# The vector engine's routing steps of a decoder layer moved to other parts of the batch loop: the first three groups over four, four and three turns, the last steps of the others two parts later

## The chip, the cores and the metric

One core of one Trainium2 chip. The metric is the device time of one launch, in microseconds, as the median of several runs. The engines are named as in the profile: PE (TensorE, matrix multiplies), DVE (VectorE), ACT (ScalarE), POOL (GpSimd), SP (SyncE, which only issues transfers).

## The reference, cut to what matters

Three residual blocks with layer norms over x of 32 batches x 112 rows x 256: self-attention, a differential cross-attention over 375 context rows (16 heads, each with two softmaxes), and a mixture of 8 experts of which each row takes two. The change touches only the choice of the experts:

```python
scores = x @ gate_w.T                                   # [3584, 8]
vals, idx = top_k(scores, 2)
mask1 = (m1 - scores) / maximum(abs(scores), m1) > 2 * jitter_eps
mult1 = softmax(where(mask1, -inf, scores))[idx[:, 0]]
mask2, p2, mult2: the same for the second choice, the first one left out
out[row] = sum over the two experts of mult * (silu(x @ w1.T) * (x @ w3.T)) @ w2.T
```

Each row is then put by expert: its place is the expert's region plus the number of earlier rows that took the same expert.

## The kernel before, in words

Four phases follow each other: `front` (self-attention and the projections of the context), `cross` (cross-attention, layer norm, gate, routing), `experts` and `finish`. All work of this change is in `cross`.

`cross` runs over turns c, one batch a turn, and every turn has PARTS = 24 parts e (8 groups of heads x 3 chunks of the 375 context rows). Each engine has its own program, written out in that order, and nothing reorders it at run time; semaphores tie the engines together. In part e of turn c

- PE computes the scores of batch c (L1306), in parts with e % 3 != 1 also two products for the row maxima of batch c+1 (`maxima`, L1316), in parts with e % 3 == 1 the weighted sums (`weigh`, L1332), and at a few parts a step of an earlier batch (`STEP_AT`: for example `out1` at part 8, `heads` at 12, `proj` at 16, `out0` at 20, `row0` at 14, `turn` at 1);
- ACT takes the exponentials of the scores (L1014), one a part, and copies of the steps;
- DVE reduces the maxima's banks, in the same parts as PE makes them, 0, 2, 3, 5, 6, 8, ... 23 (L1201, 16 a turn). At part 9 and part 21 it normalises a half of the heads (`normalise`, L1076 to L1089), at part 17 it adds the residual and takes its statistics (L1216, L1218), at part 18 their sum (L1205). At the end of a part it does the routing step that falls there (`route`).

The maxima's bank has two buffers: the products of one such part wait until the reduce of the part before the last has ended. PE's step `heads` at part 12 waits for the `normalise` of part 9.

**Routing.** The batches are routed in groups (`ROUTE_GROUPS`: 0-7, 8-15, 16-23, 24-27, 28-29, 30-31; group n ends at batch `hi`). For each group DVE does steps 2 to 21 (find the first and second choice, their gaps and weights; step 13 makes `both`, step 17 needs ACT's `ex`), then PE counts the rows before each (`rank`, at part RANK_AT = 6 of turn hi + `rank_turn(n)`), then DVE does four more steps in parts 6 to 9 of that turn, which end with the rows' places `slot_i`. `route_step(n, turn, e)` tells which step stands in which part; turn 1 is c = hi + 1. Before the change: groups 0 and 1 begin at part 8 of turn 1 and take every second part up to part 22 of turn 2, and have their rank in turn 3; groups 2 to 5 begin at part 7 of turn 1 and take every part, through part 2 of turn 2, with the rank at part 6 of that same turn. Most steps are one small instruction on 112 x 64 elements (fewer in the small groups), steps 16 to 18 are on both choices at once.

POOL, in its loop for turn c, adds `x_bias` (L960), waits for DVE's statistics (part 18), makes four tiny numbers for the layer norm (L965 to L971), and then splits a piece of the experts' weights for the last phase: three times a TENSOR_SCALAR (L943), a CAST (L947) and a TENSOR_TENSOR (L949), the store (L953). Once a group has its places, the loop also issues the scatters of its rows (`scatter`, L934, two for each batch): `batches_to_scatter` gives it two batches a turn from the rank's turn on. ACT's exponential for the routing (`ex`, L1042) stands at part 16 of turn 1, for groups 0 and 1 at part 7 of turn 2.

Of the kernel before, what the change touches and what calls it, by code (L numbers as in the profile page):

```python
# [25 lines left out]
B, T, D = 32, 112, 256  # L26
# [44 lines left out]
def wait(eng, sem, value):  # L71

    if not isinstance(value, int) or value > 0:
        eng.wait_ge(sem, value)
# [586 lines left out]
PARTS = GROUPS * CHUNKS  # L661
# [7 lines left out]
RANK_AT = 6  # L669
ROUTE_FROM, WEIGH_AT, PLACE_FROM = 7, 16, PARTS + 6  # L670
SLOW_GROUPS = 2
SLOW_FROM, SLOW_WEIGH_AT = 8, PARTS + 7
LAMBDA_AT = ((0, 4), (0, 5), (0, 6))
# [19 lines left out]
def ended_group(c):  # L693

    for n, (lo, hi) in enumerate(ROUTE_GROUPS):
        if hi == c:
            return n
    return None


def rank_turn(n):

    return 3 if n < SLOW_GROUPS else 2


def group_to_rank(c):

    for n, (lo, hi) in enumerate(ROUTE_GROUPS):
        if c == hi + rank_turn(n):
            return n  # L710
    return None


def route_step(n, turn, e):

    at = e + PARTS * (turn - 1)
    place_from = PLACE_FROM + PARTS * (rank_turn(n) - 2)
    if at >= place_from:
        return at - place_from + PARTS + 5
    if n >= SLOW_GROUPS:  # L720
        return at - ROUTE_FROM + 2
    step = (at - SLOW_FROM) // 2 + 2
    return step if (at - SLOW_FROM) % 2 == 0 and step <= 21 else None


def batches_to_scatter(c):

    for n, (lo, hi) in enumerate(ROUTE_GROUPS):
        start = lo + 2 * (c - hi - rank_turn(n))
        if c >= hi + rank_turn(n) and start < hi:  # L730
            return n, range(start, min(start + 2, hi))
    return None, ()


def cross(nc, a, cross_k, cross_q, cross_v, x1, w_halves, routed, acc, rows, table_i, table_f, w, kst, qst, ident, first_rows, last_query, before):
# [6 lines left out]
    with ExitStack() as ctx:  # L742
# [90 lines left out]
        pieces = 3  # L833
# [10 lines left out]
        with nc.Block() as block:  # L844
# [53 lines left out]
            def _(pool):  # L898
# [56 lines left out]
                for c in range(first, last):  # L955
# [17 lines left out]
                    if on(c + 2):  # L973
                        split_weights(c + 2, n, ready)
                    for at in range(pieces if on(c + 2) else 0, 4):
                        scatter(n, ready, at)
# [4 lines left out]
            def _(act):  # L981
# [26 lines left out]
                for c in range(first, last):  # L1008
                    for e in range(PARTS):
# [18 lines left out]
                        for name in ("turn", "row1", "score", "heads", "row0"):  # L1028
                            at, lag = READ_AT[name]
                            if at == e and on(c + lag):  # L1030
                                step_read(c + lag, name)
                        n = ended_group(c - 1)
                        slow = ended_group(c - 2)
                        if slow is not None and slow < SLOW_GROUPS and e == SLOW_WEIGH_AT - PARTS:
                            n, weighs = slow, True
                        else:
                            weighs = e == WEIGH_AT and n is not None and n >= SLOW_GROUPS
                        if weighs:
                            size = ROUTE_GROUPS[n][1] - ROUTE_GROUPS[n][0]
                            wait(act, gap_ready, n + 1)  # L1040
                            wait(act, route_ops, ROUTE_OPS * n)
                            nc.scalar.activation(ex[:, :, 0:size], gap[:, :, 0:size], ACT.Exp, scale=-1.0).then_inc(ex_ready, 1)  # L1042
# [6 lines left out]
            def _(dve):  # L1049
# [140 lines left out]
                for c in range(first, last):  # L1190
                    for e in range(PARTS):
# [18 lines left out]
                        if e == READ_AT["proj"][0] and on(c - 1):  # L1210
# [7 lines left out]
                            nc.vector.bn_stats(stats[:, p], r[:, p]).then_inc(stats_ready, 1)  # L1218
                        for turn in (1, 2, 3):
                            n = ended_group(c - turn)  # L1220
                            if n is not None and turn <= rank_turn(n):
                                route(n, route_step(n, turn, e))
# [74 lines left out]
            def _(pe):  # L1297
# [82 lines left out]
                def rank(n):  # L1380
# [3 lines left out]
                    if n == 0:  # L1384
                        pe.wait_ge(route_consts, 12)
                    wait(pe, read["row1"], min(hi + rank_turn(n) + 1, B))
                    wait(pe, read["score"], min(hi + rank_turn(n) - 1, B))
                    wait(pe, both_ready, n + 1)
# [375 lines left out]
```

## Time and profile before

| | |
|---|---|
| median of 3 runs | 1743.3 us (1742.9 to 1744.48) |
| the profiled execution | 1730.2 us, its span 1728.4 us |
| PE busy | 1559.6 us, 90% of the span |
| DVE busy | 1121.5 us, 65% |
| ACT busy | 907.4 us, 52% |
| POOL busy | 758.6 us, 44% |
| `cross`, first scores to last scatters | about 453 to 1155 us |

A page like this is read in shares first, then by stage (in `cross` PE is busy for about 57 of every 60 us). The timeline of one engine lists its instructions by start; a bracket says how long the engine sat idle before and who ended the wait. Rows that follow on an engine with less than the first one's length between their starts are pipelined, so a small DVE instruction of 0.2 us moves the next one by about 0.13 us.

### The profile page before, as it was taken

How to read it: one execution, taken by the hardware profiler on the slowest of the kernel's cores; microseconds unless marked ns; L12 is line 12 of the kernel's file. 1: busy time of each engine (PE TensorE's matmuls, PEld its weight loads, DVE VectorE, ACT ScalarE, POOL GpSimd, SP SyncE). 2: the span in 40 equal slices, each digit the busy share in tenths (PEclk: the TensorE clock that was granted, in tenths of full speed). 3: DMA queues.
4: the chain of work that ended last, by engine and by line, in shares of the span. 5: the costliest groups of instructions: out<-in, count | busy, mean ns of one | idle time of the engine just before them, and what ended most of it. 6: DMA issues, size and time to landing. Idle time of an engine off the chain costs nothing. (4 is left out here: it accounts for less than half of the span.)

```text
span 1728.4 us, 46425 instructions
## 1 busy us (share of the span) xinstructions
PE 1559.6 (90%) x17664; PEld 1186.3 (69%) x17664; DVE 1121.5 (65%) x2617; ACT 907.4 (52%) x2175; POOL 758.6 (44%) x916
## 2 busy tenths in 40 slices
PE   3899999996899999999999999839999999999991
PEld 2577777774466666666666666528898898898891
DVE  5566666664788889888988888644544444444443
ACT  2345445444377776777667666614444444444444
POOL 7334344332576666687578567531121111112112
PEclk9999999999699999999999999859999999999996
DMA  6666666763556555566556555157767767767745
GB/s 172 196 185 183 193 180 189 189 169 69 142 169 163 142 141 143 153 168 169 143 145 184 143 146 166 47 168 291 271 211 268 272 211 269 271 208 269 274 128 179
DMA packets 205509, 318.93 MB, mean 185 GB/s; under 512 B 61000, under 2 KB 174056, under 8 KB 205288
## 3 DMA queue, kind: packets, MB, share of 16 engines
q1 hardware_dynamic: 180648, 248.48, 47.8%
q0 software_dynamic: 21504, 66.19, 12.9%
q8 instruction: 141, 2.31, 0.5%
q10 hardware_dynamic: 3136, 1.30, 0.3%
q14 instruction: 80, 0.66, 0.1%
HBM read 224.52 MB, written 91.03 MB: 183 GB/s over the span
## 5 line engine op out<-in xcount | busy, mean ns | idle before, releaser
L1201 DVE TENSOR_REDUCE cross_mx<-cross_bank_max 112x2 f32<-112x750 f32 x512 | 460.8, 931 | 105.4 <-PE cross_bank_max L1316 103.0
L1014 ACT ACTIVATE cross_probs<-cross_bank_score 125x448 f32<-125x448 f32 x768 | 409.6, 545 | 217.0 <-PE cross_bank_score L1306 192.2
L1491 POOL DMA_INDIRECT acc<-experts_y,experts_dest_i x64 | 98.9, 1546 | 440.3 <-ACT experts_y L1528 370.8
L1306 PE MATMUL cross_bank_score<-cqst,ckst 97*125 97x448 f16 x768 | 285.0, 372 | 4.1 <-DMA cqst<-cross_neg_mx 2.1
L1568 DVE TENSOR_TENSOR experts_hid<-experts_bank_h,experts_gated 128x256 f32<-128x256 f32 (+1 forms) x288 | 113.5, 394 | 259.7 <-ACT experts_gated L1517 256.6
L1316 PE MATMUL cross_bank_max<-ckst,cqst 96*112 96x375 f16 x1024 | 259.3, 336 | 16.6 <-DVE cross_mx L1201 7.3
L1600 PE MATMUL experts_bank_h<-experts_x_hi,experts_w_more 128*128 128x256 f16 (+1 forms) x1536 | 234.0, 264 | 0.0
L1332 PE MATMUL cross_bank_out<-cross_probs,cross_val 125*32 125x112 f32 x6144 | 202.3, 265 | 0.1
L1600 PE MATMUL experts_bank_h<-experts_x_lo,experts_w_more 128*128 128x256 f16 (+1 forms) x768 | 196.3, 264 | 0.0
L1517 ACT ACTIVATE experts_gated<-experts_bank_h 128x256 f32<-128x256 f32 (+1 forms) x288 | 103.7, 360 | 164.9 <-PE experts_bank_h L1600 161.3
L1332 PEld LDWEIGHTS cross_bank_out<-cross_probs,cross_val 125*32 125x32 f32 x6144 | 139.8, 110 | 66.3 <-issue 47.9
L1316 PEld LDWEIGHTS cross_bank_max<-ckst,cqst 96*112 96x112 f16 x1024 | 128.6, 134 | 81.3 <-DVE cross_mx L1201 45.1
L1600 PEld LDWEIGHTS experts_bank_h<-experts_x_hi,experts_w_more 128*128 128x128 f16 x1536 | 145.2, 98 | 14.4
L943 POOL TENSOR_SCALAR cross_ew_big<-cross_ew 128x512 f32<-128x512 f32 x96 | 144.3, 1503 | 17.6 <-DMA w_halves<-cross_ew_half 12.8
L1306 PEld LDWEIGHTS cross_bank_score<-cqst,ckst 97*125 97x125 f16 x768 | 104.0, 136 | 64.8 <-ACT cross_probs L1014 38.3
L398 ACT ACTIVATE front_probs<-front_bank_score 112x448 f32<-112x448 f32 x128 | 68.8, 537 | 112.9 <-PE front_bank_score L556 112.9
L1509 ACT ACTIVATE experts_h_hi<-experts_hid 128x256 f16<-128x256 f32 (+1 forms) x288 | 111.2, 386 | 16.6 <-DVE experts_hid L1568 16.5
L1612 PE MATMUL experts_bank_y<-experts_w_more,experts_h_hi 128*128 128x256 f16 x704 | 117.2, 273 | 0.3
L1542 DVE TENSOR_TENSOR experts_h_lo<-experts_hid,experts_h_hi 128x256 f16<-128x256 f32 (+1 forms) x288 | 111.4, 387 | 5.6 <-ACT experts_h_hi L1509 3.9
L949 POOL TENSOR_TENSOR cross_ew_half<-cross_ew_big,cross_ew_half 128x512 f16<-128x512 f32 x96 | 111.1, 1157 | 8.2
L1600 PE MATMUL experts_bank_h<-experts_x_hi,w 128*128 128x256 f16 (+1 forms) x768 | 109.7, 258 | 1.4 <-DVE experts_x_lo L1536 1.4
L360 POOL TENSOR_TENSOR front_small<-front_mv,front_power 112x1 f32<-112x1 f32 x32 | 6.2, 192 | 207.2 <-DVE front_mv L484 207.2
(241 smaller groups left out, 3128.8 us busy)
## 6 DMA issues: line engine op xcount, KB each, us to landing
experts_w_more<-w_halves SPq DMA_DIRECT2D x24, 3072.0 KB, 12.1
w<-w_halves SPq DMA_DIRECT2D x12, 3072.0 KB, 12.6
cross_ew<-in_experts POOLq DMA_DIRECT2D x32, 768.0 KB, 6.8
w_halves<-cross_ew_half POOLq DMA_DIRECT2D x32, 768.0 KB, 7.2
ckst<-cross_k SPq DMA_DIRECT2D x96, 187.5 KB
cross_v<-front_v SPq DMA_DIRECT2D x24, 531.2 KB
cross_val<-cross_v SPq DMA_DIRECT2D x32, 398.4 KB
front_src<-in_ctx_t SPq DMA_DIRECT2D x24, 500.0 KB, 9.0
```

What stands on the lines that cost most here:

```text
L943: pool.tensor_scalar(ew_big[:, cols], ew[:, cols], WSCALE, None, ALU.mult).then_inc(ew_big_ready, 1)
L949: pool.tensor_tensor(ew_half[:, 1, cols], ew_big[:, cols], ew_half[:, 0, cols], ALU.subtract).then_inc(ew_ready, 1)
L1014: nc.scalar.activation(probs[:, e % PROBS], bank_score[e % 2][0:SC, 0:4 * T], ACT.Exp, scale=CROSS_SCALE).then_inc(probs_ready, 1)
L1201: nc.vector.tensor_reduce(mx[:, b % nb, 2 * n:2 * n + 2], bank_max[n % 2][0:T, :, 0:S], AX.X, ALU.max).then_inc(max_read, 1)
L1306: nc.tensor.matmul(bank_score[e % 2][0:SC, 0:pair_w], kst[:, p, g, k * SC:(k + 1) * SC], qst[:, p, g, :], start=True, stop=True).then_inc( ...
L1316: last = nc.tensor.matmul(bank_max[n % 2][0:T, i, 0:S], qst[0:STACK, p, u // 4, (u % 4) * T:(u % 4 + 1) * T], kst[0:STACK, p, u // 4, :], ...
L1332: last = nc.tensor.matmul(bank_out[32 * i:32 * i + 32, at * T:(at + 1) * T], val[:, p, col:col + 32], probs[:, e % PROBS, i * T:(i + 1) * ...
L1509: nc.scalar.activation(h_hi[:, p, f, 0:n], hid[:, f % 2, 0:n], ACT.Copy).then_inc(h_hi_ready, 1)
L1542: nc.vector.tensor_tensor(h_lo[:, p, f, 0:n], hid[:, f % 2, 0:n], h_hi[:, p, f, 0:n], ALU.subtract).then_inc(h_ready, 1)
L1568: nc.vector.tensor_tensor(hid[:, f % 2, 0:n], bank_h[f % 4][:, BLOCK:BLOCK + n], gated[:, f % 2, 0:n], ALU.mult).then_inc(hid_ready, 1)
L1600: last = nc.tensor.matmul(bank_h[f % 4][:, mat * BLOCK:mat * BLOCK + n], w13(j, wh, mat, k, f), xt[:, p, k, 0:n], start=at == 0, stop=at = ...
L1612: last = nc.tensor.matmul(bank_y[i][:, 0:D], ht[:, p, f, i * 128:(i + 1) * 128], w2(j, wh, f), start=f == 0 and at == 0, stop=end)
```

## The change: what it does

Groups 0 and 1 have their rank in turn 4, group 2 in turn 3, groups 3 to 5 in turn 2 as before (`RANK_TURN`). The 20 steps of groups 0 to 2 are spread evenly over those parts, from part 7 of turn 1 to part 5 of the rank's turn, that are in `FREE_PARTS` (0 to 8 and 12 to 16). For groups 0 and 1 this gives parts 7, 12, 14, 16 of turn 1, parts 1, 3, 5, 7, 12, 14, 16 of turn 2, the same parts of turn 3, and 1 and 3 of turn 4; for group 2 parts 7, 8, 12, 14, 15, 16, then 1, 2, 3, 5, 6, 7, 12, 13, 14, 16, then 0, 1, 3, 4. Groups 3 to 5 keep steps 2 to 15 at parts 7 to 20; steps 16 to 21 move from part 21 on to part 23 on. ACT's `ex` of groups 0 to 2 moves with step 13. Group 2's scatters go three batches a turn instead of two, from one turn later on, so that they end in the same turn as before.

```diff
+RANK_TURN = (4, 4, 3, 2, 2, 2)
+SCATTERED_A_TURN = (2, 2, 3, 2, 2, 2)
+FREE_PARTS = tuple(range(0, 9)) + tuple(range(12, 17))
+STEPS = 20
...
+def route_parts(n):
+
+    turns = RANK_TURN[n]
+    if turns == 2:
+        return [ROUTE_FROM + k + (2 if k >= 14 else 0) for k in range(STEPS)]
+    last = PARTS * (turns - 1) + RANK_AT
+    free = [p for p in range(ROUTE_FROM, last) if p % PARTS in FREE_PARTS]
+    return [free[k * len(free) // STEPS] for k in range(STEPS)]
...
+    return WEIGH_AT if RANK_TURN[n] == 2 else route_parts(n)[11]
...
-        start = lo + 2 * (c - hi - rank_turn(n))
-        if c >= hi + rank_turn(n) and start < hi:
-            return n, range(start, min(start + 2, hi))
+        many = SCATTERED_A_TURN[n]
+        start = lo + many * (c - hi - RANK_TURN[n])
+        if c >= hi + RANK_TURN[n] and start < hi:
+            return n, range(start, min(start + many, hi))
```

DVE's order from part 21 of turn 9 to part 5 of turn 10, group 0. `cross_mx` are the reduces of the maxima, the other names are routing steps. Before:

```order
L1131 TENSOR_TENSOR cross_gap<-cross_best,cross_second 112x64
L1132 TENSOR_TENSOR cross_equal<-cross_best,cross_second 112x64
L1201 TENSOR_REDUCE cross_mx<-cross_bank_max 112x2 x2
L1135 TENSOR_TENSOR cross_pick<-cross_equal,cross_prio 112x64
L1201 TENSOR_REDUCE cross_mx<-cross_bank_max 112x2
L1138 TENSOR_REDUCE cross_top<-cross_pick 112x8
L1201 TENSOR_REDUCE cross_mx<-cross_bank_max 112x2
L1141 TENSOR_TENSOR cross_onehot<-cross_pick,cross_top 112x64
L1201 TENSOR_REDUCE cross_mx<-cross_bank_max 112x2 x2
```

The same place now, through part 9 of turn 10 (lines are 8 higher in the changed kernel):

```order
L1209 TENSOR_REDUCE cross_mx<-cross_bank_max 112x2 x2
L1129 TENSOR_TENSOR cross_onehot<-cross_pick,cross_top 112x64
L1209 TENSOR_REDUCE cross_mx<-cross_bank_max 112x2 x2
L1132 SCALAR_TENSOR_TENSOR cross_second<-cross_onehot,cross_score 112x64
L1209 TENSOR_REDUCE cross_mx<-cross_bank_max 112x2
L1136 TENSOR_REDUCE cross_best<-cross_second 112x8
L1209 TENSOR_REDUCE cross_mx<-cross_bank_max 112x2
L1139 TENSOR_TENSOR cross_gap<-cross_best,cross_second 112x64
L1140 TENSOR_TENSOR cross_equal<-cross_best,cross_second 112x64
L1209 TENSOR_REDUCE cross_mx<-cross_bank_max 112x2 x2
```

What stood between part 18 and the reduce of part 0 is gone from there; the steps stand behind the reduces of parts 0, 3, 5 and 6.

DVE's order from part 21 of turn 29 to part 3 of turn 30, group 3. Before:

```order
L1089 TENSOR_TENSOR cross_heads<-cross_bank_step,cross_prod 112x128
L1155 SCALAR_TENSOR_TENSOR cross_keep<-cross_factor,cross_gap 112x2x32
L1160 TENSOR_TENSOR cross_picked<-cross_ex,cross_keep 112x2x32
L1201 TENSOR_REDUCE cross_mx<-cross_bank_max 112x2
L1163 TENSOR_REDUCE cross_den<-cross_picked 112x2x4
L1201 TENSOR_REDUCE cross_mx<-cross_bank_max 112x2
L1167 RECIPROCAL rows<-cross_den 112x4 x2
L1169 TENSOR_TENSOR cross_named<-cross_onehot,cross_expert 112x32
L1201 TENSOR_REDUCE cross_mx<-cross_bank_max 112x2
```

Now:

```order
L1097 TENSOR_TENSOR cross_heads<-cross_bank_step,cross_prod 112x128
L1209 TENSOR_REDUCE cross_mx<-cross_bank_max 112x2
L1163 SCALAR_TENSOR_TENSOR cross_keep<-cross_factor,cross_gap 112x2x32
L1209 TENSOR_REDUCE cross_mx<-cross_bank_max 112x2
L1168 TENSOR_TENSOR cross_picked<-cross_ex,cross_keep 112x2x32
L1171 TENSOR_REDUCE cross_den<-cross_picked 112x2x4
L1209 TENSOR_REDUCE cross_mx<-cross_bank_max 112x2
L1175 RECIPROCAL rows<-cross_den 112x4 x2
L1209 TENSOR_REDUCE cross_mx<-cross_bank_max 112x2
```

The reduce of part 23 now comes ahead of both wide steps, that of part 0 ahead of the second.

POOL's order at the end of its loops for turns 27 and 28, group 2. Before:

```order
L949 TENSOR_TENSOR cross_ew_half<-cross_ew_big,cross_ew_half 128x512
L934 DMA routed<-rows,cross_slot_i 30976x260
L953 DMA w_halves<-cross_ew_half 128x3072
L934 DMA routed<-rows,cross_slot_i 30976x260
L960 TENSOR_TENSOR cross_x_bias<-cross_x_in,cross_b_out 112x256
```

Now:

```order
L960 TENSOR_TENSOR cross_ew_half<-cross_ew_big,cross_ew_half 128x512
L945 DMA routed<-rows,cross_slot_i 30976x260
L964 DMA w_halves<-cross_ew_half 128x3072
L945 DMA routed<-rows,cross_slot_i 30976x260 x3
L971 TENSOR_TENSOR cross_x_bias<-cross_x_in,cross_b_out 112x256
```

Two more scatters stand ahead of `x_bias` and of the layer norm's numbers in these two loops.

## Rows read from the trace of the kernel before

**Rows 1.** The page: busy time, share of the span and instructions of each engine.

```profile
PE 1559.6 (90%) x17664; PEld 1186.3 (69%) x17664; DVE 1121.5 (65%) x2617; ACT 907.4 (52%) x2175; POOL 758.6 (44%) x916
```

**Rows 2.** Timeline of DVE, once a turn: start us, length us, instruction.

```profile
655.78 0.43 DVE L1218 BATCH_NORM_STATS2 cross_stats<-cross_r 112x6 f32<-112x256 f32 x1
...
699.92 0.43 DVE L1218 BATCH_NORM_STATS2 cross_stats<-cross_r 112x6 f32<-112x256 f32 x1
...
823.87 0.43 DVE L1218 BATCH_NORM_STATS2 cross_stats<-cross_r 112x6 f32<-112x256 f32 x1
...
867.82 0.43 DVE L1218 BATCH_NORM_STATS2 cross_stats<-cross_r 112x6 f32<-112x256 f32 x1
...
971.09 0.43 DVE L1218 BATCH_NORM_STATS2 cross_stats<-cross_r 112x6 f32<-112x256 f32 x1
...
1016.35 0.43 DVE L1218 BATCH_NORM_STATS2 cross_stats<-cross_r 112x6 f32<-112x256 f32 x1
...
1057.65 0.43 DVE L1218 BATCH_NORM_STATS2 cross_stats<-cross_r 112x6 f32<-112x256 f32 x1
...
1079.49 0.43 DVE L1218 BATCH_NORM_STATS2 cross_stats<-cross_r 112x6 f32<-112x256 f32 x1
...
1107.06 0.43 DVE L1218 BATCH_NORM_STATS2 cross_stats<-cross_r 112x6 f32<-112x256 f32 x1
```

**Rows 3.** Timeline of DVE in turn 14, without routing: idle before in brackets.

```profile
749.90 1.80 DVE L1201 TENSOR_REDUCE cross_mx<-cross_bank_max 112x2 f32<-112x750 f32 x2 [0.99 <-PE cross_bank_max L1316]
752.33 1.89 DVE L1201 TENSOR_REDUCE cross_mx<-cross_bank_max 112x2 f32<-112x750 f32 x2 [0.62 <-PE cross_bank_max L1316]
...
757.49 1.78 DVE L1201 TENSOR_REDUCE cross_mx<-cross_bank_max 112x2 f32<-112x750 f32 x2 [0.43 <-PE cross_bank_max L1316]
760.58 0.94 DVE L1201 TENSOR_REDUCE cross_mx<-cross_bank_max 112x2 f32<-112x750 f32 x1 [1.31 <-PE cross_bank_max L1316]
```

**Rows 4.** Timelines of PE in turns 10 and 11: holes, and the rank.

```profile
661.92 0.53 PE L1316 MATMUL cross_bank_max<-ckst,cqst 96*112 96x375 f16 x2 [0.64 <-DVE cross_mx L1201]
...
686.82 0.48 PE L1316 MATMUL cross_bank_max<-ckst,cqst 96*112 96x375 f16 x2
...
688.49 0.38 PE L1306 MATMUL cross_bank_score<-cqst,ckst 97*125 97x448 f16 x1
```

**Rows 5.** Timelines of DVE and POOL: a routing step beside POOL's instructions.

```profile
662.64 0.20 DVE L1135 TENSOR_TENSOR cross_pick<-cross_equal,cross_prio 112x64 f32<-112x64 f32 x1
...
662.15 1.49 POOL L943 TENSOR_SCALAR cross_ew_big<-cross_ew 128x512 f32<-128x512 f32 x1
...
664.59 1.05 DVE L1141 TENSOR_TENSOR cross_onehot<-cross_pick,cross_top 112x64 f32<-112x64 f32 x1
...
664.40 1.16 POOL L949 TENSOR_TENSOR cross_ew_half<-cross_ew_big,cross_ew_half 128x512 f16<-128x512 f32 x1
...
983.27 0.65 DVE L1112 TENSOR_TENSOR cross_equal<-cross_best,cross_score 112x64 f32<-112x64 f32 x1
```

**Rows 6.** Timelines of DVE, POOL and PE where turn 29 becomes turn 30.

```profile
1084.12 0.56 DVE L1155 SCALAR_TENSOR_TENSOR cross_keep<-cross_factor,cross_gap 112x64 f32<-112x64 f32 x1
...
1084.71 1.21 DVE L1160 TENSOR_TENSOR cross_picked<-cross_ex,cross_keep 112x64 f32<-112x64 f32 x1
...
1083.98 0.61 POOL L947 CAST cross_ew_half<-cross_ew_big 128x512 f16<-128x512 f32 x1
...
1084.68 1.16 POOL L949 TENSOR_TENSOR cross_ew_half<-cross_ew_big,cross_ew_half 128x512 f16<-128x512 f32 x1
...
1086.82 0.53 PE L1316 MATMUL cross_bank_max<-ckst,cqst 96*112 96x375 f16 x2 [1.68 <-DVE cross_mx L1201]
```

**Rows 7.** Busy time by stretch behind it: busy us of each engine, granted clock, DMA.

```profile
1087.60:1097.80 10.20, 9.89 (x79) 6.75 (x80) 5.69 (x14) 3.44 (x8) 9.24 (x10) 0.50 0.15 50
```

**Rows 8.** Timeline of POOL: the wait that ends a loop with four scatters, and one scatter.

```profile
722.14 0.19 POOL L965 TENSOR_TENSOR cross_small<-cross_mv,cross_power 112x1 f32<-112x1 f32 x1 [1.73 <-DVE cross_mv L1205]
...
1112.71 0.94 POOL L934 DMA_INDIRECT routed<-rows,cross_slot_i  x1 [0.31 <-issue]
```

## What the prediction says, and how it gets there

> **What bounds the kernel now.** I read the page first, then DVE's timeline once a turn, then inside single turns, then PE's and POOL's timelines where a turn is long. PE is busy for 90% of the span, DVE for 65% [rows 1]. So DVE costs time only where a reduce comes so late that PE's next products for the maxima find no free bank.
>
> The statistics of DVE stand once in every turn, so their distances are the turns' lengths. From 699.92 to 823.87 there are six turns without routing: 20.66 us each [rows 2]. The turns with routing are longer. Group 0's two long turns take 44.14 us, 2.8 over plain ones; group 1's take 43.95, 2.6 over; group 2's take 45.26, 3.9 over; group 3's first takes 21.84, 1.2 over, and its second 27.57, 6.9 over [rows 2]. That is 17.4 us in all, and nothing else of the routing of these groups can be won.
>
> Where does a plain turn have room? DVE idles 0.99 us before the reduce of part 5, 0.62 before that of part 8, 0.43 before that of part 14 and 1.31 before that of part 17: 3.35 us [rows 3]. From part 17 through part 3 it has none, since the residual, its statistics and a normalisation stand there. A step put there pushes the reduce of part 0 by its own length, and PE's products of part 3 need that reduce: a hole of 0.64 us in turn 10 [rows 4]. A step put behind that reduce, in parts 1 to 7, eats the 0.99 and 0.62; one in parts 12 to 16 eats the 0.43 and 1.31.
>
> **The change, part by part.**
>
> Groups 0 and 1, turns 2 and 3. Each turn now holds seven steps in parts 1, 3, 5, 7, 12, 14 and 16. A step moves DVE by 0.13 us (0.2 for a wide one), so some 0.6 us stand against 1.61 of idle in the first stretch and 0.5 against 1.74 in the second. What can spoil this is a longer step: the TENSOR_TENSOR of 664.59 took 1.05 us, until POOL's TENSOR_TENSOR of 664.40 ended at 665.56; another at 662.64 took 0.20 us in the middle of POOL's TENSOR_SCALAR [rows 5]. So POOL's CAST and TENSOR_TENSOR hold DVE up, its TENSOR_SCALAR does not. Turn 10 begins at about 660.0. That TENSOR_TENSOR is over 5.6 us later, the one before it about 3.3 us earlier (1.49 + 0.61 + 1.16 for a round of POOL's split [rows 5, 6]), so at 2.3. The steps at parts 1, 3 and 5 come at 1.7, 3.9 and 5.3: holds of about 0.5, 0.4 and 0.3 us, inside the 1.61. Part 7 comes under a TENSOR_SCALAR, parts 12 to 16 when POOL has finished, since no scatters run in these turns. I take 0.2 us of loss a group.
>
> The Trainium skill, "SBUF — State Buffer", section "SBUF: two separate sides", says that a VectorE instruction with two SBUF inputs and a GpSimd one that reads SBUF exclude each other for the whole instruction. By that rule the TENSOR_SCALAR would hold the steps too; the row at 662.64 speaks against it, and the sum does not use it.
>
> The rank stays. In turn 11 PE's maxima start at 686.82, end 0.48 later, and the next scores start at 688.49 [rows 4]: 1.2 us by that, up to 1.35 since scores usually start before the maxima have drained. I take 1.3 in each group, moved but not removed. Group 0: 2.8 - 1.3 - 0.2 = **1.3 us** won; group 1: 2.6 - 1.3 - 0.1 = **1.2 us**.
>
> Group 2. Its pair at part 8 stays there, with the same phase of POOL, since no scatters run in turn 25 in either kernel; one of the pair takes 0.65 us [rows 5], and as it stands ahead of the normalisation of part 9, for which PE's step at part 12 waits, it keeps costing about 0.7. The other 18 steps go into the idle stretches; the rank costs 1.3 in turn 27. 3.9 - 1.3 - 0.7 = **1.9 us** won. Bounds: 1.2 if half of the steps are held, 2.6 if the pair is hidden too.
>
> Scatters. Two more in POOL's loops for turns 27 and 28, each 0.94 us and 0.31 of issue: 2.5 us against the 1.73 that POOL waits at the end of a loop [rows 8]. POOL starts its next chain 0.75 us late in turn 28 and, since turn 29 is long itself, some 0.3 to 0.7 late in turn 29. ACT takes the chain's result at part 23, five parts after the sum, 4.3 us at 0.86 a part; the chain's own four small instructions leave more than 0.75 of that, so I cost the lateness at nothing, bound 0 to 0.7 us. What it does move is where POOL's CAST and TENSOR_TENSOR fall in turn 29, for group 3.
>
> Group 3, turn 29. Steps 2 to 15 stay, and only POOL's phase differs. 1.2 before; I take 0.9, between 0.6 and 1.5: **0.3 us** won.
>
> Group 3, turn 30. Before, the two wide steps stand between the normalisation and the reduce of part 23. The first is held by a CAST (0.56 us), the second by a TENSOR_TENSOR (1.21 us, to 1085.9), and PE sits 1.68 us before the products that need this reduce [rows 6]. Right behind it the granted clock is 0.50, which is 1.2 of 2.4 GHz, for 10.2 us in which PE is busy for 9.89 [rows 7]. Of the 6.9 us over, 1.7 is the wait, 1.3 the rank, and 3.9 is left for the clock; half of the 9.89 would be 4.9, the upper bound. Now the reduce of part 23 is ahead of both, that of part 0 between them. The first wide step comes at about 1085.0, when the TENSOR_TENSOR runs to 1085.84 or, with POOL 0.3 us later, in the gap ahead of it. The reduce of part 0 then ends between 1086.0 and 1086.8, and PE, which stood ready at 1085.14 (1086.82 less 1.68) for the products ahead, wants it about 0.7 us behind that: holes of 0.2 to 1.1 us, together 0.9 at my value. That wins **0.8 us** by itself. The longest hole that no fall of the clock follows in these turns is 0.64 [rows 4], the one that it follows is 1.68 [rows 6]. Mine is nearer to the first, so the clock should stay at 1.00: **3.9 us** more.
>
> Groups 4 and 5 have no maxima beside them; two parts more there are worth nothing.
>
> Sum, against the profiled execution: 1.3 + 1.2 + 1.9 + 0.3 + 0.8 + 3.9 = 9.4 us of its 1730.2. The median is 13.1 us above that execution, and what makes it so no view shows. I carry the difference over unchanged: 1743.3 - 9.4 = 1733.9 us.
>
> **Rivals.**
>
> A: the clock gives nothing. Either a hole of about 1.1 us is still long enough, or the timed runs never had the fall at turn 30 (one execution is profiled). The 13.1 us speak for some doubt. For the forecast speaks that the three runs lie within 1.6 us, less than the 3.9 that a fall which comes and goes would make. Then 5.5 us are won: 1737.8 us.
>
> B: the steps are held longer than I count, because POOL's TENSOR_SCALAR holds some of them as well, or the phases drift. Of the steps at part 7 and part 2, one in each turn would wait for up to 1.49 us [rows 5], 0.4 to 0.7 beyond the idle: about 2.5 us over the five turns. With A's clock 3.0 are won: 1740.3 us. 662.64 speaks against it. This is what the skill's rule above would give.
>
> C: slower. The six scatters push POOL so far that the layer norm's numbers reach PE's step `turn` late, in turns 28 and 29. It decides once POOL is late by more than the chain's spare, which no row shows and which I put at 1 us or more; a PE hole like the 1.68 [rows 6] in both turns is 3.4 us, and each may bring a half clock of 3.9: 11.2 - 5.5 = 5.7 us slower, 1749.0 us. My 0.75 and 0.3 to 0.7 us speak against it, though not by much.
>
> D: the steps do not land in the idle stretches at all, since a plain turn's phase is not that of a turn with routing, and the gains are halved and the clock gives nothing: (9.4 - 3.9) / 2 = 2.8 us, 1740.5 us.
>
> **How the numbers follow.** Forecast 0.50, A 0.27, B 0.08, D 0.10, C 0.05. About 0.2%, 3.5 us, is what a measurement of this kernel can tell. Faster by more: the forecast, A without the tail in which a rank or a hold costs more (0.25), half of B and a little of D: 0.80. Within: the rest of A, B and D, 0.15. Slower: 0.05. The range runs from 1731.0 (the clock worth 4.9 and group 2's pair hidden, with the rest at its better ends) to 1740.0 (between B and A): it leaves out C, D and half of B.
>
> **What would show it.** In the profile after: turns 9 to 11 and 17 to 19 at 20.7 us, turns 12, 20 and 27 at about 22.0; turn 25 at about 21.3 and turn 26 plain; DVE idle no longer all of 0.99 and 0.62 in the routing turns. PE's wait near the start of turn 30 under 1.1 us and no clock of 0.50 before turn 31; turn 30 near 22.8 us. A wait of POOL for `mv` that is gone in turns 28 and 29, without a wait of ACT's normalisation there. I am wrong if the long turns are only moved, if the clock falls in another turn, or if PE waits for DVE in parts 5 to 9 of turns 10, 11, 18, 19 and 26.

## The result, and the profile after

The changed kernel takes 1736.0 us (median of 15 runs, 1731.35 to 1740.79) against 1742.9 us for the kernel before (15 runs, 1737.53 to 1748.33). The ratio is 0.996, with a 95% interval from 0.9948 to 0.9971. So 6.9 us were won, 0.4%. The prediction was 1733.9 us, with a range from 1731.0 to 1740.0. The time alone does not tell the forecast from its rival A: 1736.0 lies 2.1 us from the one and 1.8 us from the other (1737.8). The traces have to.

The profiled execution of the changed kernel took 1738.59 us, which is 8.4 us *more* than the one of the kernel before (1730.2). Both are true: a kernel can be faster by its times and slower by one pair of traces. So the traces are read here place by place.

The lengths of the turns come from the statistics of DVE, as in [rows 2]. Timeline of DVE of the kernel after, once a turn (start us, length us, instruction):

```profile
660.19 0.43 DVE L1226 BATCH_NORM_STATS2 cross_stats<-cross_r 112x6 f32<-112x256 f32 x1
...
723.77 0.43 DVE L1226 BATCH_NORM_STATS2 cross_stats<-cross_r 112x6 f32<-112x256 f32 x1
744.42 0.43 DVE L1226 BATCH_NORM_STATS2 cross_stats<-cross_r 112x6 f32<-112x256 f32 x1
...
827.05 0.43 DVE L1226 BATCH_NORM_STATS2 cross_stats<-cross_r 112x6 f32<-112x256 f32 x1
...
890.45 0.43 DVE L1226 BATCH_NORM_STATS2 cross_stats<-cross_r 112x6 f32<-112x256 f32 x1
...
973.07 0.43 DVE L1226 BATCH_NORM_STATS2 cross_stats<-cross_r 112x6 f32<-112x256 f32 x1
...
1037.12 0.43 DVE L1226 BATCH_NORM_STATS2 cross_stats<-cross_r 112x6 f32<-112x256 f32 x1
1057.78 0.43 DVE L1226 BATCH_NORM_STATS2 cross_stats<-cross_r 112x6 f32<-112x256 f32 x1
1081.95 0.43 DVE L1226 BATCH_NORM_STATS2 cross_stats<-cross_r 112x6 f32<-112x256 f32 x1
1104.41 0.43 DVE L1226 BATCH_NORM_STATS2 cross_stats<-cross_r 112x6 f32<-112x256 f32 x1
```

A plain turn is still 20.65 us (723.77 to 744.42). Everything over 20.66 a turn is a cost, and it can be set beside the sum of the prediction:

| place | over plain, before [rows 2] | over plain, after | won | predicted |
|---|---|---|---|---|
| group 0 (after: three turns, 63.58 us) | 2.82 | 1.60 | 1.2 | 1.3 |
| group 1 (after: three turns, 63.40 us) | 2.63 | 1.42 | 1.2 | 1.2 |
| group 2 (after: three turns, 64.05 us) | 3.94 | 2.07 | 1.9 | 1.9 |
| end of turn 28, and turn 29 | 1.18 | 3.51 | -2.3 | 0.3 |
| turn 30 | 6.91 | 1.80 | 5.1 | 4.7 |
| sum | 17.5 | 10.4 | 7.1 | 9.4 |

Four terms of five came out within 0.4 us, and one has the wrong sign. The sum of 7.1 agrees with the times, 6.9 (5.1 to 9.1 by the interval).

Timeline of DVE of the kernel after, in turn 10, where four steps in a turn stood before and seven now (idle before in brackets):

```profile
666.10 0.50 DVE L1129 TENSOR_TENSOR cross_onehot<-cross_pick,cross_top 112x64 f32<-112x64 f32 x1
...
671.28 1.89 DVE L1209 TENSOR_REDUCE cross_mx<-cross_bank_max 112x2 f32<-112x750 f32 x2 [0.24 <-PE cross_bank_max L1324]
...
676.45 0.94 DVE L1209 TENSOR_REDUCE cross_mx<-cross_bank_max 112x2 f32<-112x750 f32 x1 [0.30 <-PE cross_bank_max L1324]
```

The idle of 0.99 us in [rows 3] is gone, eaten by steps like the first row's, which POOL holds to 0.50 us, and the 0.62 is down to 0.24, but some is left in each stretch. So the turn stays plain: the 1.35 us over it are gone, and the rank's 1.5 us stand where they were predicted, in turn 12 (701.62 to 723.77 was 22.15 us).

Turn 30, PE's wait and the stretch behind it. Timeline of DVE and POOL, then PE, then busy time by stretch (from:to, length, busy us of PE, PEld, DVE, ACT and POOL, granted clock, DMA share, GB/s) of the kernel after:

```profile
1087.42 0.95 DVE L1163 SCALAR_TENSOR_TENSOR cross_keep<-cross_factor,cross_gap 112x64 f32<-112x64 f32 x1
1088.29 0.93 DVE L1209 TENSOR_REDUCE cross_mx<-cross_bank_max 112x2 f32<-112x750 f32 x1
...
1087.13 1.16 POOL L960 TENSOR_TENSOR cross_ew_half<-cross_ew_big,cross_ew_half 128x512 f16<-128x512 f32 x1
...
1089.27 0.53 PE L1324 MATMUL cross_bank_max<-ckst,cqst 96*112 96x375 f16 x2 [1.00 <-DVE cross_mx L1209]
...
1087.50:1097.70 10.20, 8.78 (x116) 5.88 (x115) 9.44 (x23) 6.32 (x15) 9.42 (x9) 1.00 0.09 27
```

The first wide step is held by POOL's TENSOR_TENSOR until 1088.29, as it was expected to be. Only one of the two steps now stands ahead of the reduce of part 0, so PE sits 1.00 us where it sat 1.68 in [rows 6], and the clock that stood at 0.50 in [rows 7] stays at 1.00: 116 matmuls in 10.2 us instead of 79.

And the term that failed. Timelines of ACT, DVE, POOL and PE of the kernel after, where turn 28 becomes turn 29:

```profile
1056.15 1.58 ACT L1025 ACTIVATE cross_probs<-cross_bank_score 125x448 f32<-125x448 f32 x3 [0.36 <-PE cross_bank_score L1314]
1060.20 1.58 ACT L1025 ACTIVATE cross_probs<-cross_bank_score 125x448 f32<-125x448 f32 x3 [2.47 <-PE cross_bank_score L1314]
...
1060.24 1.78 DVE L1209 TENSOR_REDUCE cross_mx<-cross_bank_max 112x2 f32<-112x750 f32 x2 [0.97 <-PE cross_bank_max L1324]
...
1055.82 0.98 POOL L945 DMA_INDIRECT routed<-rows,cross_slot_i  x1 [0.30 <-issue]
1057.10 0.94 POOL L945 DMA_INDIRECT routed<-rows,cross_slot_i  x1 [0.30 <-issue]
1058.35 0.94 POOL L945 DMA_INDIRECT routed<-rows,cross_slot_i  x1 [0.30 <-issue]
...
1057.79 0.40 PE L1314 MATMUL cross_bank_score<-cqst,ckst 97*125 97x448 f16 x1
```

PE made scores at 1057.79, in 0.40 us. ACT, which has nothing else to do, takes them only at 1060.20, 2 us after they were done, and DVE goes on at 1060.24, in the same moment. Neither waits for POOL by the program; both wait for PE. What ends just before is a run of three scatters on POOL without anything between them, from 1055.82 to 1059.29. Before the change no loop with maxima had such a run: its four scatters stood singly, each behind a round of POOL's work on the weights or behind its store.

The same thing, larger, is in turn 31. Timelines of ACT and POOL of the kernel after, and busy time behind them:

```profile
1108.60 0.97 ACT L1025 ACTIVATE cross_probs<-cross_bank_score 125x448 f32<-125x448 f32 x2
1113.29 0.54 ACT L1025 ACTIVATE cross_probs<-cross_bank_score 125x448 f32<-125x448 f32 x1 [3.73 <-remote]
...
1107.51 0.99 POOL L945 DMA_INDIRECT routed<-rows,cross_slot_i  x1 [0.16 <-issue]
...
1111.29 0.94 POOL L945 DMA_INDIRECT routed<-rows,cross_slot_i  x1 [0.30 <-issue]
...
1114.30:1121.10 6.80, 6.53 (x63) 4.61 (x64) 0.43 (x3) 3.46 (x9) 0.00 (x0) 0.50 0.00 1
```

Four scatters, ACT idle for 3.73 us, and behind it the clock at 0.50 for 6.8 us. The kernel before has these four scatters too, as it splits no weights so late. So turn 31 is not a cost of the change, as the second trace of the kernel before shows below.

### The profile page after: what moved, and what is told of

It reads as the page before. It is cut to its first block and busy times, and to the rows that moved or that the text cites. A ratio compares the mean times of both kernels' runs of the same rounds, so it can differ in the third digit from the quotient of the medians.

```text
span 1736.9 us, 46425 instructions
## 1 busy us (share of the span) xinstructions
PE 1562.7 (90%) x17664; PEld 1189.9 (69%) x17664; DVE 1120.1 (64%) x2617; ACT 905.7 (52%) x2175; POOL 758.0 (44%) x916
```

## Why the two traces seem to say the opposite

**The kernel before, profiled again.** The median of before lies 13.1 us over its profiled execution, and the prediction carried this over unexplained. One more profile of the same kernel was to show what it is.

> The kernel before once more, for a second trace. In the traces of e1 to e4 PE's and ACT's hand-overs stand still for 2 to 4 us in turn 31 beside four scatters in a row; in the first trace of before they do not. Theory S (scatters in a row hold them up, and the first trace was an exception): stalls of 3.4 and 2.7 us in turn 31, none in turns 28 and 29, the wait of 1.68 us and a half clock at turn 30. Rival (e1 to e4 brought them in): turn 31 without stalls again.

It took 1749.45 us (one run). Timeline of ACT in turn 31, PE's wait at the start of turn 30, and busy time of two stretches, of this second trace of the kernel before:

```profile
1124.84 0.54 ACT L1014 ACTIVATE cross_probs<-cross_bank_score 125x448 f32<-125x448 f32 x1 [3.61 <-remote]
...
1095.98 0.53 PE L1316 MATMUL cross_bank_max<-ckst,cqst 96*112 96x375 f16 x2 [1.67 <-DVE cross_mx L1201]
...
500.30:510.50 10.20, 9.91 (x72) 6.51 (x73) 3.76 (x4) 5.41 (x14) 8.90 (x9) 0.50 0.59 120
...
1097.70:1107.90 10.20, 10.08 (x83) 6.82 (x86) 6.04 (x12) 3.52 (x9) 9.22 (x11) 0.50 0.21 77
```

The routing turns repeat the first trace within 0.2 us each: 1.67 us of wait, then the clock at 0.50 for 10.2 us at the start of turn 30. Two other things are new. The stall of 3.6 us in turn 31 is there. From the statistics of turn 30 to the experts' first product (1182.72) it is 66.6 us, against 57.8 in the first trace (1107.06 to 1164.85) and 66.3 in the kernel after (1104.41 to 1170.71). And the clock stands at 0.50 for 10.2 us near 500, in turns 1 and 2, which takes 8.1 us; the kernel after has it too (3.9 + 4.0 = 7.9 us), the first trace of before doesn't. Of the fourteen traces four have it, in a part of the program that no kernel here changes, and PE sits idle for 1.4 to 3.3 us shortly before it or as it begins.

So the two traces add up. After less before is -3.5 up to the start of turn 1 (470.56 and 474.07), +7.9 in turns 1 and 2, -7.1 in the routing turns, +8.5 from turn 31 to the experts' first product, and +2.6 from there to the end: +8.4, as measured. Eleven of the fourteen traces have four unspaced scatters in turn 31; in ten of them ACT takes scores 2.0 to 3.4 us late, and the first trace of before is the eleventh. Why nothing stalled in it is not known. The stall behind the 13.1 us is likely, since nearly every trace has it; how often the timed executions have it, or the fall in turns 1 and 2, no run shows.

## Each part of the change alone

**Groups 0 and 1 only**, on the kernel before:

```diff
-SLOW_GROUPS = 2
+RANK_TURN = (4, 4, 2, 2, 2, 2)
```

(groups 0 and 1 take the parts of the changed kernel, groups 2 to 5 the old ones, two batches of scatters a turn everywhere)

> The kernel before, with only groups 0 and 1 spread over four turns in the free parts; group 2, the last steps of groups 3 to 5 and the scatters as before (two batches a turn). Theory (the steps were in DVE's full stretch and now are in its idle ones): turns 10 and 18 at 20.7 us, turns 9 to 11 and 17 to 19 together 2.6 us shorter beside the rank, so 2.5 us faster than before; turns 28 and 29 as before (20.66 and about 21.8), and the fall of the clock at turn 30 where it was. Rival (the phase of POOL alone decides the holes): the gain is under 1 us.

1739.74 us against 1741.05, ratio 0.9988 [0.9969, 1.0007]: not told from no change by the times. The trace gives the sizes: turns 11 and 19 are 0.11 over plain and 12 and 20 are 1.47 and 1.31, 3.0 in all instead of 5.5, the 2.5 us expected. Its turn 30 is as before (6.93 over).

**Group 2 only**, with its scatters three batches a turn:

```diff
+RANK_TURN = (3, 3, 3, 2, 2, 2)
+SCATTERED_A_TURN = (2, 2, 3, 2, 2, 2)
```

> The kernel before, with only group 2 changed: three turns and its scatters three batches a turn. Theory (holes): turns 25 to 27 together 1.9 us shorter than before. Theory S (three scatters in a row on POOL hold back what PE's and ACT's instructions hand on): a stall of 1 to 3 us in turns 28 and 29, which takes most of it back, so within 1 us of before. Rival (the stalls in the changed kernel's turns 28, 29 and 31 were chance): 1.9 us faster and no stall.

1740.25 us against 1741.05, ratio 0.9988 [0.9969, 1.0007]. Turns 25 and 27 are 0.66 and 1.31 over (3.94 before, so 2.0 won). Turns 28 and 29 are 1.22 and 2.94 over instead of 0 and 1.18, and ACT stands 1.98 us beside finished scores at the end of turn 28 and 1.30 us in turn 29. So group 2's gain is given back by its own scatters: 2.0 won, 3.0 lost.

**The last steps two parts on, only**:

```diff
-        return at - ROUTE_FROM + 2
+        return [ROUTE_FROM + k + (2 if k >= 14 else 0) for k in range(STEPS)]
```

(for groups 3 to 5; the second line stands in the function that lists the parts)

> The kernel before, with only the last steps of groups 3 to 5 two parts later. Theory: PE's wait at the start of turn 30 falls from 1.68 us to under 1.1, the clock stays at 1.00 through turn 30, turn 30 comes to about 22.6 us instead of 27.6 and the kernel is 4 to 5 us faster. Rival (the fall of the clock comes by chance and not with this wait): 0.8 us faster only, and a stretch of half clock at turn 30 or elsewhere in the phase.

1736.64 us against 1741.05, ratio 0.9978 [0.9959, 0.9997]: 4.4 us by the medians, 0.5 to 7.1 by the interval. Busy time of the first 10 us of turn 30 in this kernel, and below it the same stretch where only groups 0 and 1 are moved (shifted by the 2.5 us or so by which that turn starts elsewhere), then PE's waits around it in each (in total, times, longest):

```profile
1087.00:1097.00 10.00, 8.59 (x115) 5.73 (x114) 9.23 (x23) 6.26 (x15) 9.20 (x9) 1.00 0.08 25
...
PE cross_bank_max L1333 <- DVE cross_mx L1218: 1.0, 1, 1.0
```

```profile
1089.50:1099.50 10.00, 9.87 (x79) 6.73 (x80) 5.49 (x13) 3.25 (x8) 9.04 (x10) 0.50 0.14 44
...
PE cross_bank_max L1333 <- DVE cross_mx L1218: 1.9, 2, 1.7
```

Turn 30 is 1.80 over plain instead of 6.91, by this edit alone. A wait of 1.0 us is followed here by no fall of the clock; 1.7 and 0.2 behind it are, in each of the five traces that have them. By its trace, 5.1 of 7.1 us, this edit is the larger part of the whole gain, and it is the shifting of the last six steps by two parts.

The length of a wait does not settle it by itself. Near 495 us the trace with group 2 alone has PE wait 1.58 and then 0.49 us, and the clock stays at 1.00. At the same place the trace of the next kernel (the scatters only) has 1.37 and 0.48 us, and the clock is at 0.50 for 6.8 us behind them.

**The scatters only**: the kernel before with its old routing, and group 2's scatters three batches a turn in the loops for turns 26 and 27:

```diff
+SCATTERED_A_TURN = (2, 2, 3, 2, 2, 2)
```

> The kernel before, with nothing changed but group 2's scatters: six in each of POOL's loops for turns 26 and 27 instead of four, then four. Theory S: every step of DVE stands where it stood, and still a stall of 1.3 to 2 us appears in turns 27 and 28, beside the three scatters in a row behind the store. Rival (the moved steps of group 2 made the stalls): turns 27 and 28 plain.

1742.82 us (one run) against 1741.12. Timelines of ACT and POOL at the end of turn 27 of this kernel:

```profile
1040.78 1.58 ACT L1034 ACTIVATE cross_probs<-cross_bank_score 125x448 f32<-125x448 f32 x3 [2.51 <-PE cross_bank_score L1323]
...
1036.35 0.97 POOL L954 DMA_INDIRECT routed<-rows,cross_slot_i  x1 [0.30 <-issue]
...
1038.87 0.93 POOL L954 DMA_INDIRECT routed<-rows,cross_slot_i  x1 [0.30 <-issue]
```

The same stall, 2.05 us from the end of the scores, with the same three scatters, and another of 1.32 us in turn 28. Turns 27 and 28, plain before, are 1.30 and 0.56 over, and turn 29 is 0.61 instead of 1.18: 1.3 us lost in all. Nothing of the routing has moved there, so the run of scatters is enough for the stalls. The loss is smaller than the 2.3 us of the changed kernel and the 3.0 of group 2 alone, with stalls as long: part of what a stall costs depends on the turn in which it falls.

## What the scatters do, and how to place them

**In pairs.** Each of the three rounds in which POOL splits the weights is followed by two scatters, and none is left for the end of the loop:

```diff
-                        scatter(group, ready, i)
+                        for at in ((i,) if len(ready) < 3 else (2 * i, 2 * i + 1)):
+                            scatter(group, ready, at)
```

> The changed kernel, with group 2's six scatters a turn issued two behind each of the three rounds of POOL's split instead of one, one and then four around the store: same number, no more than two in a row while the split runs. Theory S (scatters in a row stall PE): no stall in turns 28 and 29, 2 to 3 us faster than the changed kernel, 9 to 10 faster than before. Rival (POOL is late by the number of scatters, wherever they stand): same as the changed kernel, with ACT or PE waiting in turns 28 and 29 as there.

1735.04 us against 1741.05, ratio 0.997 [0.9951, 0.9989], no different from the changed kernel. Timelines of ACT and POOL in turn 28 of this kernel:

```profile
1041.27 0.98 ACT L1035 ACTIVATE cross_probs<-cross_bank_score 125x448 f32<-125x448 f32 x2 [1.44 <-PE cross_bank_score L1324]
...
1038.34 1.06 POOL L954 DMA_INDIRECT routed<-rows,cross_slot_i  x1 [0.17 <-issue]
1039.70 0.96 POOL L954 DMA_INDIRECT routed<-rows,cross_slot_i  x1 [0.30 <-issue]
```

Two in a row stall already: ACT takes scores 1.10 us late here, and 1.45, 1.30 and 1.28 us behind three other pairs. Turns 28 and 29 are 2.07 and 2.81 over, worse than in the changed kernel (1.25 and 2.26). I had expected no stall; that was wrong.

**Two batches a turn again**, by one more table, so that no loop with maxima has more than four scatters (those of groups 3 and 4 begin one turn later for it):

```diff
+SCATTER_FROM = (12, 20, 27, 31, 33, 34)
...
-        start = lo + many * (c - hi - RANK_TURN[n])
+        start = lo + 2 * (c - SCATTER_FROM[n])
```

> The changed kernel with group 2's scatters at two batches a turn from turn 27 to 30, group 3's in turns 31 and 32, group 4's in 33. Theory S: while the split runs no two scatters follow each other without the split's or the store's work between them, so no stall in turns 28 and 29, turn 28 plain and turn 29 at 1.2 us or less over plain: 3.5 us less than in the changed kernel's trace up to turn 31, and about 2 to 3 us faster timed. Rival (the moved rank and steps bring the loss in turns 28 and 29): as the changed kernel.

1730.84 us against 1740.8, ratio 0.9946 [0.9932, 0.9959]: 10.0 us faster than before. Rank and steps stand as in the changed kernel, and yet turn 28 is plain and turn 29 is 1.17 over, so the whole loss there came from the scatters; the routing turns are 8.0 over in all, 9.5 less than before. That is close to the 9.4 us of the prediction. Timelines of ACT and POOL in turn 31 of this kernel:

```profile
1100.86 0.97 ACT L1034 ACTIVATE cross_probs<-cross_bank_score 125x448 f32<-125x448 f32 x2
1105.52 0.54 ACT L1034 ACTIVATE cross_probs<-cross_bank_score 125x448 f32<-125x448 f32 x1 [3.69 <-remote]
...
1099.78 0.99 POOL L954 DMA_INDIRECT routed<-rows,cross_slot_i  x1 [0.16 <-issue]
```

The stall in turn 31 is left. Three kernels went after it, from this one.

**A memset between them**, of 128x1024 on a buffer that is not read any more, so that POOL's scatters stand apart by about 1 us:

```diff
+                        if 22 <= b < 28 and at:
+                            pool.memset(ew_big[:, 0:1024], 0.0).then_inc(spaced, 1)
+                            wait(pool, spaced, spaces[0])
```

> As e6, with a memset of 128x1024 on POOL (0.95 us by the row of a 128x1032 one) between the scatters of a row in the loops for turns 30 to 32. If a pause of 1 us is enough, as the store's 0.9 us between two scatters is in the loops with the split, the stalls of 3.3 and 2 us in turn 31 are gone, with the half clock that follows, and it is 4 to 6 us faster than e6. If only the landing of the one before (3.4 us) helps, the stalls stay or shrink a little and it is within 1 us of e6.

1727.18 us against 1741.12, ratio 0.9929 [0.9903, 0.9955]: 13.9 us faster than before, where the kernel without memsets was 10.0; the two intervals overlap, so the trace has to tell. Timelines of ACT and POOL in turn 31 of this kernel:

```profile
1105.87 0.54 ACT L1042 ACTIVATE cross_probs<-cross_bank_score 125x448 f32<-125x448 f32 x1 [0.39 <-PE cross_bank_score L1331]
...
1103.44 0.99 POOL L962 DMA_INDIRECT routed<-rows,cross_slot_i  x1 [0.16 <-issue]
1104.44 0.97 POOL L960 MEMSET cross_ew_big<- 128x1024 f32 x1
1105.69 0.94 POOL L962 DMA_INDIRECT routed<-rows,cross_slot_i  x1 [0.28 <-POOL cross_ew_big L960]
```

ACT waits 0.39 us where it waited 3.69, and from the start of turn 31 to the experts' first product it is 55.4 us instead of 62.8. POOL is busier than before, and yet PE's results come through at once. So it is not that POOL works, nor how many scatters there are: it is scatters back to back. One trace without a stall could be chance, as the first of before shows; three kernels space these scatters, this one and the next two, and none of their traces has it.

**Each scatter of batches 22 to 25 waits for the one before it to land**:

```diff
+                        if 22 <= b < 26:
+                            wait(pool, scattered, 16 * (2 * b + k))
```

> As e6, with each scatter of batches 22 to 25 (the loops for turns 30 and 31) waiting on POOL for the landing of the one before; the later ones as in e6, since e8 showed that waits there make the tail longer. Theory S: no stall at part 2 of turn 31, the half clock shorter or gone, 3 to 5 us faster than e6. Rival (the longer scatter loop delays the layer norm's numbers and the tail as in e8): slower than e6 by some us.

1723.85 us against 1741.12, ratio 0.9911 [0.9889, 0.9934]: 17.3 us faster than before, where the change brings 6.9; the best of all, and 7.3 better than without the wait, for 3 to 5 expected. Timelines of ACT and POOL in turn 31, and busy time from there, of this kernel:

```profile
1099.59 0.96 ACT L1036 ACTIVATE cross_probs<-cross_bank_score 125x448 f32<-125x448 f32 x2
1100.94 0.54 ACT L1036 ACTIVATE cross_probs<-cross_bank_score 125x448 f32<-125x448 f32 x1 [0.39 <-PE cross_bank_score L1325]
...
1098.89 0.99 POOL L956 DMA_INDIRECT routed<-rows,cross_slot_i  x1 [0.55 <-issue]
1103.88 0.94 POOL L956 DMA_INDIRECT routed<-rows,cross_slot_i  x1 [4.00 <-DMA routed<-rows,cross_slot_i]
...
1100.00:1110.20 10.20, 7.97 (x137) 5.08 (x129) 3.52 (x17) 7.46 (x19) 1.87 (x2) 1.00 0.17 47
1110.20:1122.90 12.70, 9.60 (x136) 5.70 (x128) 4.53 (x25) 7.41 (x18) 4.71 (x8) 1.00 0.13 39
```

No stall at part 2 (at part 11 ACT is 0.5 us late), and the clock stays at 1.00 until 1122.9. From the start of turn 31 (1099.59) to the experts' first product (1154.70) it is 55.1 us; without the wait it was 62.8 (1100.86 to 1163.62).

**The same wait for batches 22 to 29**, so for scatters behind the last turn too:

```diff
+                        if n in (3, 4) or b == 22 or b == 23:
+                            wait(pool, scattered, 16 * (2 * b + k))
```

> As e6, and from turn 30 on, up to group 4, each scatter waits on POOL for the landing of the one before it, so that none is issued while another is under way. Theory S (it is scatters issued upon each other that hold PE and ACT up): no stalls in turn 31, 5 to 8 us less there with the half clock that follows them, so 5 us faster than e6. Rival (each single scatter costs its share, or the stall has another cause): stalls as in e6, and nothing gained.

1747.77 us against 1740.8, ratio 1.0048 [1.0029, 1.0066]: slower than before. Timeline of POOL, and its waits for a landing from turn 30 on (in total, times, longest), of this kernel:

```profile
1109.05 0.94 POOL L956 DMA_INDIRECT routed<-rows,cross_slot_i  x1 [2.42 <-DMA routed<-rows,cross_slot_i]
...
POOL routed L956 <- DMA routed<-rows,cross_slot_i: 41.7, 12, 6.6
```

The stall at part 2 is gone here too. At part 11 ACT is still 0.8 us late, and the clock is at 0.50 from 1113.7 to 1117.1, behind waits of PE of 1.13, 0.36, 1.03 and 0.44 us. But from one of these scatters to the next it is now 3.4 us at the least, and 5.3 to 7.6 us in five cases of thirteen, instead of 1.24. Behind turn 31 the experts need the last scatter, and their first product comes 80 us behind the start of turn 31 (55.1 with the wait for batches 22 to 25 alone, 62.8 with none). In this kernel the pause pays only where something else is running that a stall would hold up.

**Spreading the routing further.** Two kernels tried to win what is left over plain, both from the one with two batches a turn. The one moves group 2's pair from part 8 to part 13; the other does that, gives group 3 three turns and starts group 4 at part 10:

```diff
-RANK_TURN = (4, 4, 3, 2, 2, 2)
+RANK_TURN = (4, 4, 3, 3, 2, 2)
...
```

(the line of the second kernel; the lists of parts are left out)

> As e6, with group 2's pair of steps moved from part 8 to part 13 of turn 25 and nothing else. Theory (holes): turn 25 plain, 0.7 us less up to turn 31; timed at the edge of what can be told, 0.7 faster than e6. Rival (it comes back later): no difference up to turn 31.

> As e6, and besides group 2's pair of steps moved from part 8 to part 13, group 3 over three turns in parts 12 to 16, 1 to 7 and 12 to 16, and group 4 from part 10 on. Theory (holes): turn 25 plain (0.7 less), turn 29 plain (1.2 less), turn 30 plain and its rank in turn 31 (1.8 less, 1.3 of it moved to a turn in which PE has other work to wait for), so 2 to 3.5 us faster than e6. Rival (turn 31 and the tail take it back): as e6.

With the pair moved, turn 25 is plain (0.70 over without), and the time is 1732.66 us against 1741.12, ratio 0.9957 [0.9941, 0.9973]: not told from 0.9946, so the 0.7 us are in the trace and not in the times. With all three the time is 1733.34 against 1740.8, ratio 0.9968 [0.9952, 0.9983]. Turn 30 is 0.14 over plain and turn 31 starts 3.2 us earlier (1097.68 against 1100.86). But the experts' first product comes at 1163.76 against 1163.62: all of it is given back. Turn 31, which now has the rank, is 2.0 us longer, and the rest is lost behind it, where ACT is 3.2 us late beside the next four scatters, for 1.9 without the edit. By the medians this kernel is 2.5 us slower than the one it starts from; 2 to 3.5 faster was expected, and the rival was nearer.

## Why the prediction was right, and where it was wrong

**Groups 0 and 1**: right in size and in kind. 1.2 and 1.2 us came for 1.3 and 1.2. The steps were held by POOL's CAST and TENSOR_TENSOR (the 0.50 in turn 10) and the idle took it. The rank stayed, 1.5 in turn 12 and 1.3 in turn 20. Rival B, with 2.5 us of holds beyond the idle, and rival D fall with turns 10 and 11 at 0.12 us or less over plain.

**Group 2**: right. 1.9 us, and turn 25 keeps 0.77 us of its pair, for 0.7 predicted.

**Turn 30**: right, 5.1 for 4.7. The hole was 1.00 us where I had put 0.9 together, and the clock stayed up. Rival A (the clock gives nothing) was the one to fear; by the median alone it would not fall. The prediction also misread its lower bound: it took 0.64 us as the longest hole that no fall of the clock follows, but the same trace has 0.78 in turn 26, 0.76 in turn 29 and, at 1113.88 in turn 31, 1.13, all with the clock left at 1.00. The hole of 1.00 was safer than it looked. The kernel with this edit alone, and the second trace of before, show that the fall at turn 30 is no accident of one execution: it came in each of the five traces with the hole of 1.67 or 1.68 and in none of the nine without it.

**Scatters and turn 29**: wrong, and this is the step that failed: "so I cost the lateness at nothing". The lateness was near to what was computed and cost nothing that shows at the end of turn 28: POOL's chain at the end of turn 28 starts without a wait for `mv`, 0.65 us late, and ACT's normalisation did not wait for it. What the step left out is what the scatters do to others while they run. I had looked at them as 2.5 us of POOL's time, and asked who waits for POOL. ACT and DVE don't wait for POOL here; they wait for PE, and a run of three scatters holds up what PE hands on to them. 3.51 us over plain stand where 0.9 was put. Of these 2.6 us, 2.3 are the scatters, by the kernel with two batches a turn, and 0.3 is the gain that POOL's later phase was to bring in turn 29, which is 1.17 over without them and was 1.18 before. The sum fell short by 2.3 and not by 2.6 since turn 30 gave 0.4 more: that the total came near is in part luck. Rival C named the right cause with the wrong mechanism: it had the six scatters delay POOL's numbers, at 1.7 us of hole in two turns. The holes of PE were 1.04 and 1.07 us, the clock did not fall behind them, and so it did not decide the sign.

**The 13.1 us** were carried over unchanged. That came out, without a reason known at the time, and it hid the largest thing in this kernel: 8 to 9 us lie in turn 31 and behind it, where four scatters stand in a row and the clock falls behind the stall. The wait for a landing in turns 30 and 31 won most of them.

**What is open.** Which path the scatters block is not shown. ACT and DVE resume together. Singles with 0.9 us or more of other POOL work between them mostly do no harm, but not never: in turn 15 of two traces (group 2 alone; the pair moved) ACT takes scores 0.8 and 0.9 us late beside a single scatter, and the turn is 0.4 and 0.3 us over plain. Why the first trace of the kernel before shows no stall in turn 31 is not known either. The fall of the clock in turns 1 and 2 was not studied, and what beside the length of PE's waits decides a fall is open.

## What to carry to other kernels

An instruction on an idle engine is not free because its engine is: two to four indirect DMAs in a row on POOL, which nobody waited for, stopped ACT and DVE for 1 to 4 us at a time, and a pause of 1 us between them took the stall away. Price a hole of PE by what comes behind it: here 0.7 us less of a wait was worth 5.1 us, as the clock stayed up. And when the median lies far above the profiled execution, take a second profile before the sum is made: what it hides may be larger than what the change brings.

## What the runs showed of the hardware

- A run of two or more scatters (DMA_INDIRECT, 0.94 us each with 0.30 of issue between) held up what PE handed to ACT and DVE: 1.1 to 1.5 us behind two, 1.3 to 2.05 behind three, 1.9 to 4.1 in turn 31, where four stand in a row (in ten traces of eleven). Single ones mostly did not; 0.5 to 0.9 us was the most.
- A scatter that waits for the landing of the one before starts 2.42 us after it has ended in most cases; so issue to landing is about 3.4 us there. In five cases of thirteen (the kernel with waits for batches 22 to 29) it was 5.3 to 7.6 us.
- At the start of turn 30 PE's wait of 1.00 us left the granted clock at 1.00; 1.67 or 1.68 us, with 0.16 to 0.26 behind it, was each time followed by 0.50 (1.2 GHz) for 10.2 us. In turns 1 and 2 a wait of 1.58 us left it at 1.00 and one of 1.37 was followed by 0.50 for 6.8 us.
- POOL's CAST and TENSOR_TENSOR held VectorE's instructions with two inputs until they ended (0.50 and 1.05 us for instructions that took 0.20 elsewhere), and its TENSOR_SCALAR did not: of the instructions with two inputs that ran wholly inside one, in the traces before and after, most took 0.15 to 0.23 us, four 0.36 to 0.65, and each ended before it did. The Trainium skill, "SBUF — State Buffer", section "SBUF: two separate sides", would have all of them do so; [rows 5] and turns 10 and 11, which stayed plain, speak against it for the TENSOR_SCALAR.
